# Adaptive-norm transformer block: the modulation's row sums by quarters of the output columns, its first weights in two loads, and angle tables spread by another engine

## The chip, the cores and the metric

The kernel runs on one core of one Trainium2 chip. A core has five engines with instruction streams of their own: TensorE (PE, matmuls; its weight loads are listed as PEld), VectorE (DVE), ScalarE (ACT), GpSimd (POOL) and SyncE (SP, which here issues most DMAs). They meet through semaphores. Matmul results land in PSUM, all else in SBUF. The metric is the device time of one execution in microseconds, the median over repeated runs.

## The reference, cut to what matters

```python
mod = (_silu(c) @ wmod).reshape(2, 6, 1, -1)          # c is 2 x 512, wmod 512 x 3072
sa, ca, ga, sb, cb, gb = (mod[:, k] for k in range(6))
ga, gb = signs * max(abs, 0.25)
h = _layernorm(x) * (1 + ca) + sa                     # x is 2 x 1024 x 512
x = x + ga * attention(h)                             # 16 heads, rotary angles, causal softmax
h = _layernorm(x) * (1 + cb) + sb
x = x + gb * ffn(h)                                   # hidden width 2048
```

The modulation is six vectors of 512 numbers for each of the two batch entries. It needs the whole of `wmod`, 6 MB; its first third, `sa` and `ca`, is needed before the first projection. The rotary tables are cosines and sines of 1024 positions and 16 frequencies.

## The kernel before, in words

The order of every engine's work is written out by hand; each engine has one function, and nothing reorders it. Work goes by token tiles of 128 rows (16 tiles: 8 for each batch entry), and projections by groups of 4 tiles. f32 products that need precision are made of three matmuls of rounded parts: a value is copied into a high part (the rounded type f32r), and the rest, value minus high part, is its low part.

**The front, up to about 40 us.** SP issues the loads in this order (L500 to L514): `c`, x tiles 0 and 1, the first third of the modulation weights (`wmod_a`, 2 MB, one load), the two angle tables, x tiles 2 and 3, the q, k and v weights (`wqkv`, three loads of 1 MB), x tiles 4 and 5; then, once PE has read the first modulation weights, the second third of them, and further x tiles as buffers come free.

DVE normalises tiles (`norm1`, L1298): statistics (L1285, L1288), the root on ACT (`std_of`, L1003), the reciprocal (L1293), and subtraction and scaling into `xn` (L1295). PE transposes each tile in four 128x128 pieces (`transpose_xn`, L649, line L656). The modulation is applied to the transposed tiles in PSUM, by ACT for tile 0 (`modulate`, L1017) and by DVE for tiles 1 to 3 (`modulate_v`, L1311), which gives `h1`. ACT copies `h1` into its high part (`high_h`, L1026); the low part is subtracted by POOL for tiles 0 and 2 (`low_h`, L1667) and by DVE for tiles 1 and 3 (`low_v`, L1320). The wqkv weights are split likewise: the high part by ACT (`high_w`, L1049), the low part by DVE (`low_w`, L1328 and L1331).

**The modulation vectors.** `silu_c` holds silu(c) as four chunks of 32 columns, of which two are not zero (the two batch entries). `mod_row_sums(n)` (L631 to L639) makes, for each of two vectors and each of the four chunks of the 512 inputs, one f32 matmul of 512 output columns. The four chunks write to four different groups of 32 partitions of `wide[1]`, so that the four partial sums lie on different partitions. ACT copies all 128 x 1024 of it to `mod_rows` (`take_rows`, L1035). `mod_columns(n)` (L641 to L647) makes 8 matmuls with pieces of 128 columns of `mod_rows` as weights and `sel`, a 128 x 2 matrix of ones and zeros, as the moving operand: this adds the four partial sums and turns the result so that the 512 features lie on partitions, as the transposed tiles need it. DVE adds one to `ca` and writes both to `modcol` (L1439), after which `mod_done` is raised. The three thirds of the weights go through this one after another: n = 1 in the front, n = 2 and n = 3 amid the projections (L831 to L836; row sums in rounds 1 and 4, columns in rounds 2 and 5).

**The angle tables.** They arrive as 128 positions x 8 tiles x 32 columns with every frequency twice. DVE takes every second column and repeats it into 32 columns for each tile (`cos_x`, `sin_x`, L1432). PE turns them (`turn_table`, L764 to L771): for each of 4 tiles, four f32 matmuls with the identity as the moving operand write four equal copies to the four groups of 32 partitions. ACT copies the result from PSUM (`take_table`, L1054).

**PE's order in the front** (L773 to L837): transposes of tiles 0 and 1, row sums, columns, transposes of tiles 2 and 3, a wait for `mod_done`, the first half of the cosine table, the first half of the sine table (after tile 0 is modulated, whose bank it takes), then the projections (`project_qk`, L673; `project_v`, L690) in rounds. Round 0 holds the other half of the tables too. The first projection waits for the high parts of tiles 0 and 1 and of the q and k weights; its third part waits for both POOL's and both of DVE's low parts.

**ACT's order** (L1056 to L1073): roots of tiles 0 and 1, the copy of the row sums, roots of tiles 2 and 3, the high part of the first wqkv weights, modulation of tile 0, high parts of tiles 0 to 3, two table halves, the rest of the weights.

**DVE's order** (L1424 to L1449): `sel`, tiles 0 and 1, the two table copies, tiles 2 and 3, `modcol`, modulation of tiles 1 to 3, the low part of the first wqkv weights, low parts of tiles 1 and 3, tile 4, the low parts of the other weights.

**POOL's order**: constants, then the low parts of tiles 0 and 2 (L1680), then the low parts of the rounds.

The attention and the FFN behind the projections are not touched by the change. In the FFN POOL subtracts low parts (L1795) while DVE adds and subtracts weights (`sum_w`, L1508 to L1513). POOL's `high_wo` (L1724) is a plain copy of 128x512 into f32r.

## Time and profile before

| what | value |
|---|---|
| median of 3 runs | 1017.44 us (1016.49 to 1018.39) |
| the profiled execution's own time | 1019.48 us |
| its span in the profile | 1017.7 us |
| PE, DVE, ACT, POOL busy, share of the span | 98%, 69%, 43%, 43% |

Every time in the profile counts from the start of the span of that one execution. Busy time of PE is modelled, so 98% does not mean that PE runs at its peak. In a list of instructions a row gives the start, the duration, the engine and line of the code, what is written and read with sizes, the number of instructions merged, and in brackets the idle time before it with what ended it. The chain of waits goes back from the last instruction to what released each step.

### The profile page before, as it was taken

Reading aid. Unit: us, or ns where it says so; the run is one execution under the profiler, and the core shown is the slowest. Engines: PE = TensorE matmul, PEld = TensorE weight load, DVE = VectorE, ACT = ScalarE, POOL = GpSimd, SP = SyncE. Lnnn points to the kernel's source line nnn. Section 1 sums busy time; section 2 is a strip of 40 time slices with the busy share of each in tenths; the row PEclk is TensorE's granted clock in tenths of the full one; section 3 lists DMA queues with packets and bytes.
Section 4 is the critical chain, followed back from the end, with each engine's and each line's share of the span. In section 5 each row is a group of like instructions: output and inputs, shape, how many; then the busy total and the mean of one; then the engine's idle time right before and its main releaser. Section 6 shows DMA issues by size and latency. Waiting matters only on the chain.

```text
span 1017.7 us, 13654 instructions
## 1 busy us (share of the span) xinstructions
PE 994.7 (98%) x4793; PEld 729.6 (72%) x4793; DVE 706.6 (69%) x1483; ACT 441.0 (43%) x797; POOL 433.0 (43%) x334
## 2 busy tenths in 40 slices
PE   5999999999999999999999999999999999999998
PEld 3787888655555555554887888888888888888887
DVE  4856677576776676771699987787988555566655
ACT  3543432555655555557464445555432222221220
POOL 1243444243332253333257765566683333323341
PEclk9999999999999999999999999999999999999999
DMA  9363665456465466434524355342474543344312
GB/s 349 116 213 119 179 187 167 128 119 144 96 130 116 102 141 136 99 79 126 169 74 181 138 207 207 144 177 111 190 287 178 185 163 104 138 166 166 132 55 82
DMA packets 40003, 152.67 MB, mean 150 GB/s; under 512 B 8560, under 2 KB 9344, under 8 KB 30848
## 3 DMA queue, kind: packets, MB, share of 16 engines
q1 hardware_dynamic: 32192, 96.23, 28.8%
q10 hardware_dynamic: 7744, 55.58, 18.9%
q8 instruction: 38, 0.62, 0.3%
q14 instruction: 29, 0.24, 0.1%
HBM read 96.74 MB, written 50.47 MB: 145 GB/s over the span
## 4 chain that ended last, share of the span: by engine, by line
PE 82%; DVE 7%; DMA 4%; POOL 3%; issue 3%; ACT 1%; SPq 0%; DVEq 0%; POOLq 0%; ACTq 0%
PE bank L958 15%; PE bank L757 12%; PE wide L958 11%; PE bank L977 9%; PE wide L977 9%; PE wide L673 6%; PE wide L734 5%; PE wide L709 4%; PE bank L690 3%; PE bank L734 2%; PE bank L709 2%; DMA wmod_sb<-wmod_a_dram 1%; DMA qk_scr<-roped_lo 1%; DMA dens<-x_cols 1%; PE wide L637 1%
## 5 line engine op out<-in xcount | busy, mean ns | idle before, releaser
L958 PE MATMUL bank<-x_op,w_op 128*128 128x512 f32 x768 | 180.8, 390 | 0.9 <-DVE hidden L1591 0.7
L958 PEld LDWEIGHTS bank<-x_op,w_op 128*128 128x128 f32 x768 | 143.5, 188 | 31.9 <-issue 1.8
L1099 ACT ACTIVATE probs<-wide 128x512 f32<-128x512 f32 x194 | 109.1, 600 | 77.6 <-PE wide L734 75.3
L757 PE MATMUL bank<-probs,v_all 128*33 128x512 f32 (+3 forms) x768 | 137.8, 490 | 0.0
L958 PE MATMUL wide<-x_op,w_op 128*128 128x512 f32 x576 | 135.8, 389 | 0.0
L1795 POOL TENSOR_TENSOR hid_lo<-hidden,hid_hi 128x1024 fp32r<-128x1024 f32 x32 | 79.5, 2485 | 124.7 <-ACT hid_hi L1196 124.7
L1709 POOL TENSOR_SCALAR_AFFINE_SELECT probs<-probs 128x512 f32<-128x512 f32 (+1 forms) x80 | 44.0, 550 | 195.7 <-ACT probs L1099 195.7
L958 PEld LDWEIGHTS wide<-x_op,w_op 128*128 128x128 f32 x576 | 108.0, 188 | 22.5 <-issue 0.2
L1388 DVE CUSTOM_DVE_ANT_0 wide<-wide,mask 128x384 f32<-128x384 f32 (+3 forms) x172 | 82.8, 490 | 44.4 <-PE wide L709 44.1
L757 PEld LDWEIGHTS bank<-probs,v_all 128*33 128x33 f32 x768 | 38.3, 110 | 60.1 <-issue 34.8
L734 PE MATMUL wide<-qk 98*128 98x512 f32 (+3 forms) x242 | 77.3, 376 | 2.8 <-DVE negmax L1391 1.6
L1196 ACT ACTIVATE hid_hi<-hidden 128x1024 fp32r<-128x1024 f32 x32 | 33.7, 1057 | 102.0 <-PE bank L977 66.5
L709 PE MATMUL wide<-qk 96*128 96x512 f32 (+2 forms) x240 | 74.1, 345 | 0.6 <-DVE negmax L1388 0.6
L1786 POOL TENSOR_TENSOR dn_st<-dn_st,gates 128x512 f32<-128x512 f32 x32 | 40.8, 1296 | 73.6 <-DMA dn_st<-wffn_dram 73.6
L1673 POOL TENSOR_TENSOR roped_lo<-turn,roped_hi 128x512 fp32r<-128x512 f32 x32 | 41.7, 1318 | 71.0 <-ACT roped_hi L1031 71.0
L1099 ACT ACTIVATE probs<-bank 128x512 f32<-128x512 f32 x94 | 56.2, 601 | 35.2 <-PE bank L734 32.9
L734 PEld LDWEIGHTS wide<-qk 98*128 98x128 f32 x242 | 42.0, 189 | 38.9 <-issue 25.5
L977 PE MATMUL bank<-w_dn,hid_hi 128*128 128x512 f32 x256 | 68.5, 389 | 0.0
L977 PE MATMUL wide<-w_dn,hid_hi 128*128 128x512 f32 x256 | 68.4, 389 | 0.0
L1391 DVE TENSOR_REDUCE negmax<-wide 128x1 f32<-128x512 f32 x83 | 57.0, 687 | 13.0 <-PE wide L709 13.0
L1597 DVE TENSOR_TENSOR x_res<-bank,x_res 128x512 f32<-128x512 f32 x64 | 42.9, 686 | 24.9 <-PE bank L977 24.9
L977 PEld LDWEIGHTS bank<-w_dn,hid_hi 128*128 128x128 f32 x256 | 48.0, 188 | 10.3 <-issue 0.4
(186 smaller groups left out, 1902.9 us busy)
## 6 DMA issues: line engine op xcount, KB each, us to landing
w_scr<-w_op ACTq DMA_DIRECT2D x16, 1792.0 KB, 6.4
w_op<-w_scr SPq DMA_DIRECT2D x16, 1792.0 KB, 7.5
qk<-qk_scr ACTq DMA_DIRECT2D x42, 512.0 KB, 8.2
qk_scr<-roped_hi SPq DMA_DIRECT2D x32, 256.0 KB
qk_scr<-roped_lo SPq DMA_DIRECT2D x32, 256.0 KB
dn_st<-wffn_dram SPq DMA_DIRECT2D x16, 512.0 KB, 3.9
gu_st<-wffn_dram SPq DMA_DIRECT2D x7, 1024.0 KB, 5.5
x_t<-x_dram SPq DMA_DIRECT2D x16, 256.0 KB, 10.2
```

Of the source, the lines that this page charges most:

```text
L673: inst = nc.tensor.matmul(qk_bank[k % 2][:, tok], ww[:, w0:w0 + 2 * P - 1:2], a[c % 2][:, f * TC + tok.start:f * TC + tok.stop], start=(n ...
L709: nc.tensor.matmul(ring_bank(pair, k)[:, 0:width], stack(pair)[0:3 * DH, q0:q0 + P], stack(pair)[0:3 * DH, c0:c0 + width], start=True, sto ...
L734: inst = nc.tensor.matmul(exp_bank(slot, u)[:, c:c + width], tile[0:3 * DH + 2, k0:k0 + P], tile[0:3 * DH + 2, u * S + q0:u * S + q0 + wid ...
L757: inst = nc.tensor.matmul(bank[half][64 * u:64 * u + DH + 1, q:q + width], v_all[:, v0:v0 + DH + 1], probs[slot % NPB][:, u * TC + c:u * T ...
L958: inst = nc.tensor.matmul(ps_bank(product_bank(m, k)), w_cols(m, wp, w, 1)[:, f * P:(f + 1) * P], x_op[x][:, (2 * xp + f) * TC:(2 * xp + f ...
L977: inst = nc.tensor.matmul(ps_bank(down_bank(k, t)), a[spare(u)][k][:, m * TC + t * P:m * TC + (t + 1) * P], w_dn[spare(u)][part][:, m * D: ...
L1099: nc.scalar.activation(probs[slot % NPB][:, u * TC:(u + 1) * TC], exp_bank(slot, u), ACT.Exp).then_inc(exp_done, 1)
L1388: nc.vector.tensor_tensor_reduce(ps, ps, mask[:, TC - width:TC], -1.0, -MASKED, ALU.add, ALU.min, dst).then_inc(ring_read, 1)
L1391: nc.vector.tensor_reduce(dst, ps, AX.X, ALU.max, negate=True).then_inc(ring_read, 1)
L1597: nc.vector.tensor_tensor(tile, ps_bank(down_bank(k, t)), tile, ALU.add).then_inc(res_done, 1)
L1709: pool.affine_select(out=blocks, in_=blocks, compare_op=ALU.is_ge, fill=0.0, base=0, pattern=[[0, 2], [0, n], [1, P]], channel_multiplier= ...
L1795: pool.tensor_tensor(hid_lo[spare(u)][k][:, :], hidden[k][:, :], hid_hi[spare(u)][k][:, :].bitcast(F32), ALU.subtract).then_inc(hid_lo_don ...
```

## The change

The row sums are made by quarters of the 1024 output columns: each of the four groups of 32 partitions holds 256 output columns, and the four chunks of the inputs add up in PSUM. `mod_rows` is then 128 x 256, and two matmuls with eight moving columns, picked from the identity, give the columns; `sel` and its semaphore go. The first third of the modulation weights is loaded in two halves (chunks 0 and 1, then 2 and 3) with x tiles 2 and 3 between them, and the angle tables after both. PE's order becomes: tiles 0 and 1, half of the row sums, tile 2, the other half, tile 3, columns, tables; the first row sums lie in `wide[0]`, so the first table half no longer waits for `mod_done`. ACT copies the row sums after the roots of all four tiles, and the first wqkv weights after the modulation of tile 0. The table copies go from DVE to POOL, with each frequency pair repeated over 128 columns, in four copies (two for each half of the tables); PE then turns each tile's table by one transpose.

```diff
+MG = 2 * D // 4
...
-        cos_x = sb("cos_x", NI * DH, F32, 18 * KB)
-        sin_x = sb("sin_x", NI * DH, F32, 19 * KB)
+        cos_x = sb("cos_x", NI * P, F32, 28 * KB)
+        sin_x = sb("sin_x", NI * P, F32, 186 * KB)
...
-        mod_rows = sb("mod_rows", 2 * D, F32, 60 * KB)
+        mod_rows = sb("mod_rows", MG, F32, 60 * KB)
...
+        def mod_bank(n):
+            return wide[0] if n == 1 else wide[1]
...
+            def load_mod_first(k):
+                view = "p (s f d) -> p s f d"
+                sp.dma_start(wmod_sb[:, :].rearrange(view, s=2, f=NF)[:, :, 2 * k:2 * k + 2, :],
+                             wmod_a.rearrange(view, s=2, f=NF)[:, :, 2 * k:2 * k + 2, :]).then_inc(wmod_first[k], 16)
...
-            sp.dma_start(wmod_sb[:, :], wmod_a[:, :]).then_inc(wmod_in, 16)
+            load_mod_first(0)
+            load_x(2)
+            load_x(3)
+            load_mod_first(1)
             sp.dma_start(cos_sb[:, :], cos[:, NI * DH:2 * NI * DH]).then_inc(cos_in, 16)
             sp.dma_start(sin_sb[:, :], sin[:, NI * DH:2 * NI * DH]).then_inc(cos_in, 16)
-            load_x(2)
-            load_x(3)
...
-            def mod_row_sums(n):
-
-                pe.wait_ge(wmod_in, 16 * n)
-                for kk in range(2):
-                    for f in range(NF):
-                        w0 = (kk * NF + f) * D
-                        inst = nc.tensor.matmul(wide[1][32 * f:32 * (f + 1), kk * D:(kk + 1) * D], silu_c[:, 32 * f:32 * (f + 1)],
-                                                wmod_sb[:, w0:w0 + D], start=True, stop=True)
-                inst.then_inc(rows_mm, 1)
+            def mod_row_sums(n, chunks=range(NF)):
+
+                for f in chunks:
+                    if n > 1 and f == 0:
+                        pe.wait_ge(wmod_in, 16 * (n - 1))
+                    if n == 1 and f % 2 == 0:
+                        pe.wait_ge(wmod_first[f // 2], 16)
+                    for g in range(4):
+                        w0 = (g // 2 * NF + f) * D + g % 2 * MG
+                        inst = nc.tensor.matmul(mod_bank(n)[32 * g:32 * (g + 1), 0:MG], silu_c[:, 32 * f:32 * (f + 1)],
+                                                wmod_sb[:, w0:w0 + MG], start=(f == 0), stop=(f == NF - 1))
+                if chunks[-1] == NF - 1:
+                    inst.then_inc(rows_mm, 1)
...
                 pe.wait_ge(rows_out, n)
-                for o in range(2 * NF):
-                    inst = nc.tensor.matmul(wide[1][:, o * B:(o + 1) * B], mod_rows[:, o * P:(o + 1) * P], sel[:, :],
-                                            start=True, stop=True)
+                cols = mod_bank(n)[:, 0:2 * NF * B].rearrange("p (g j b) -> p j g b", g=4, j=2)
+                rows_of = ident[:, :].rearrange("p (g r) -> p g r", r=32)[:, :, 0:B]
+                for j in range(2):
+                    inst = nc.tensor.matmul(cols[:, j], mod_rows[:, j * P:(j + 1) * P], rows_of, start=True, stop=True)
...
-                    x0 = (h * TPC + t) * DH
-                    for r in range(4):
-                        inst = nc.tensor.matmul(table_halves[w][h][32 * r:32 * (r + 1), t * P:(t + 1) * P], tile[:, x0:x0 + DH],
-                                                ident[:, :], start=True, stop=True)
+                    x0 = (h * TPC + t) * P
+                    inst = nc.tensor.transpose(table_halves[w][h][:, t * P:(t + 1) * P], tile[:, x0:x0 + P], ident[:, :])
...
             transpose_xn(0)
             transpose_xn(1)
-            mod_row_sums(1)
-            pe.wait_ge(sel_done, 1)
+            mod_row_sums(1, range(2))
+            transpose_xn(2)
+            mod_row_sums(1, range(2, NF))
+            transpose_xn(3)
             mod_columns(1)
-            transpose_xn(2)
-            transpose_xn(3)
             pe.wait_ge(table_x, 2)
-            pe.wait_ge(mod_done, 1)
             turn_table(0, 0)
...
                 if st == 0:
+                    pe.wait_ge(table_x, 4)
                     turn_table(0, 1)
...
-                nc.scalar.activation(mod_rows[:, :], wide[1][:, :], ACT.Copy).then_inc(rows_out, 1)
+                nc.scalar.activation(mod_rows[:, :], mod_bank(n)[:, 0:MG], ACT.Copy).then_inc(rows_out, 1)
...
                 std_of(i % 2, i + 1)
-                if i == 1:
-                    take_rows(1)
-            high_w(0)
+            take_rows(1)
             act.wait_ge(mod_done, 1)
             modulate(0)
+            high_w(0)
             high_h(0)
...
-            nc.vector.tensor_reduce(sel[:, :], ident[:, :].rearrange("p (f r) -> p r f", r=32)[:, 0:B, :], AX.X, ALU.add
-                                    ).then_inc(sel_done, 1)
             norm1(0)
             norm1(1)
-            dve.wait_ge(cos_in, 32)
-            for tile, table in ((cos_x, cos_sb), (sin_x, sin_sb)):
-                src = table[:, :].rearrange("p (t j e) -> p t j e", t=NI, e=2)[:, :, :, 1]
-                nc.vector.tensor_copy(tile[:, :].rearrange("p (t u j) -> p t u j", t=NI, u=2),
-                                      src.unsqueeze(2).broadcast_to([P, NI, 2, DH // 2])).then_inc(table_x, 1)
...
+            def spread_tables(h):
+                for tile, table in ((cos_x, cos_sb), (sin_x, sin_sb)):
+                    src = table[:, :].rearrange("p (t j e) -> p t j e", t=NI, e=2)[:, h * TPC:(h + 1) * TPC, :, 1]
+                    pool.tensor_copy(tile[:, h * TPC * P:(h + 1) * TPC * P].rearrange("p (t r j) -> p t r j", t=TPC, j=DH // 2),
+                                    src.unsqueeze(2).broadcast_to([P, TPC, 2 * P // DH, DH // 2])).then_inc(table_x, 1)
+
+            pool.wait_ge(cos_in, 32)
+            spread_tables(0)
+            spread_tables(1)
             low_h(0)
             low_h(2)
```

## Rows read from the trace of the kernel before

**Rows 1.** The page, busy time of each engine (us, share of the span, instructions).

```profile
PE 994.7 (98%) x4793; PEld 729.6 (72%) x4793; DVE 706.6 (69%) x1483; ACT 441.0 (43%) x797; POOL 433.0 (43%) x334
```

**Rows 2.** The chain of waits in order of time, 0 to 47 us: start, duration, step.

```profile
2.20 11.17 DMA wmod_sb<-wmod_a_dram
...
13.41 3.68 PE wide L637 x16
...
17.11 1.03 ACT mod_rows L1035
...
18.28 3.56 PE wide L645 x16
...
22.14 0.70 DVE h L1311 x2
...
28.98 1.28 DVE h_lo L1320 x2
...
34.50 2.29 DVE wqkv_lo L1331
...
40.66 5.83 PE wide L673 x24
```

**Rows 3.** The chain further on: the second row sums and columns.

```profile
49.66 1.85 PE wide L637 x16
...
60.49 1.68 PE wide L645 x16
```

**Rows 4.** Stretches: window, length, busy by engine, granted clock, DMA share, GB/s.

```profile
0.00:11.90 11.90, 2.20 (x8) 1.43 (x8) 3.25 (x9) 3.36 (x5) 2.15 (x12) 1.00 0.77 260
13.40:17.10 3.70, 3.64 (x16) 0.59 (x16) 1.37 (x4) 0.00 (x0) 0.00 (x0) 1.00 1.03 427
24.00:40.00 16.00, 14.38 (x176) 11.41 (x168) 14.34 (x22) 9.82 (x17) 2.52 (x2) 1.00 0.38 142
```

**Rows 5.** Instructions in order of time, PE's transposes and table turnings.

```profile
9.92 1.12 PE L656 MATMUL bank<-ident,xn 128*128 128x128 f32 x4 [0.86 <-DVE xn L1295]
...
23.56 1.85 PE L769 MATMUL wide<-ident,cos_x 128*32 128x128 f32 x32
...
25.23 1.05 PE L769 MATMUL bank<-ident,sin_x 128*32 128x128 f32 x32
...
39.73 0.60 PE L656 MATMUL bank<-ident,xn 128*128 128x128 f32 x4
```

**Rows 6.** Instructions in order of time, DVE's first work on tile 2.

```profile
14.84 0.69 DVE L1285 BATCH_NORM_STATS2 stat<-x_t 128x6 f32<-128x512 f32 x1 [0.28 <-DMA x_t<-x_dram]
```

**Rows 7.** Instructions in order of time, DVE, ACT and POOL in the front.

```profile
7.73 0.69 DVE L1285 BATCH_NORM_STATS2 stat<-x_t 128x6 f32<-128x512 f32 x1
...
9.31 0.55 DVE L1295 TENSOR_SCALAR xn<-x_t,mv,rstd 128x512 f32<-128x512 f32 x1
...
20.34 1.89 ACT L1049 ACTIVATE wqkv_hi<-wqkv_st 128x2048 fp32r<-128x2048 f32 x1
...
22.14 1.50 ACT L1017 ACTIVATE h<-bank,modcol 128x128 f32<-128x128 f32 x4
...
24.39 1.28 POOL L1667 TENSOR_TENSOR h_lo<-h,h_hi 128x512 fp32r<-128x512 f32 x1 [21.38 <-ACT h_hi L1026]
...
25.98 3.09 DVE L1328 SCALAR_TENSOR_TENSOR wqkv_lo<-wqkv_st,wqkv_hi 128x2048 fp32r<-128x2048 f32 x1
...
32.29 2.29 DVE L1331 TENSOR_TENSOR wqkv_lo<-wqkv_st,wqkv_hi 128x2048 fp32r<-128x2048 f32 x1
```

**Rows 8.** Line 1724, POOL: durations min/median/max in ns, first and last start.

```profile
L1724 POOL CAST wo_hi<-wo_st x8: 599/609/614, 205.7 to 414.4; 128x512 fp32r<-128x512 f32 x8
```

**Rows 9.** Instructions in order of time in the FFN, POOL beside DVE.

```profile
552.91 2.40 POOL L1795 TENSOR_TENSOR hid_lo<-hidden,hid_hi 128x1024 fp32r<-128x1024 f32 x1 [1.92 <-ACT hid_hi L1196]
...
552.59 0.42 DVE L1509 TENSOR_TENSOR w_sum<-gu_early 128x256 f32<-128x256 f32 x1
553.04 2.55 DVE L1511 TENSOR_TENSOR w_sum<-w_sum,gu_early 128x256 f32<-128x256 f32 x1
```

More of the change, by code:

```diff
@@ L195, in adaln_block @@
         mask = keep("mask", TC, BF16)
-        sel = keep("sel", B)
         gates = keep("gates", 2 * B * D)
@@ L297, in adaln_block @@
         table_x, table_t, table_out = sem("table_x"), sem("table_t"), sem("table_out")
-        sel_done, rows_mm, rows_out = sem("sel_done"), sem("rows_mm"), sem("rows_out")
+        rows_mm, rows_out = sem("rows_mm"), sem("rows_out")
+        wmod_first = [sem(f"wmod_first{k}") for k in range(2)]
         hv_done, lv_done = sem("hv_done"), sem("lv_done")
@@ L1436, in _ @@
             dve.wait_ge(mod_mm, 1)
-            ps_kinds = wide[1][:, 0:2 * NF * B].rearrange("p (k n) -> p k n", k=2)
+            ps_kinds = mod_bank(1)[:, 0:2 * NF * B].rearrange("p (k n) -> p k n", k=2)
             for kind in (SA, CA):
```

## The prediction

> **What bounds the kernel now.** The page comes first: TensorE (PE) is busy for 994.7 us of a span of 1017.7 us [rows 1]. So there are two places to save: where PE stands idle, and work that PE itself does in its dense stretches. The chain of waits in order of time shows both. Ahead of 40 us it runs over PE only in part [rows 2]: the first modulation weights land at 13.37 us, the row sums follow to 17.09, ScalarE (ACT) copies them to 18.14, the column products end at 21.84, two tiny VectorE (DVE) operations follow, and at 22.14 DVE and ACT begin to apply the modulation. I call this moment M. From M to 40.66 the chain is DVE's, with short steps of ACT between; PE waits for it. From 40.66 PE works without a gap, and two more pairs of row sums and column products lie in the chain itself, 1.85 and 1.68 us each [rows 3] (one pair is shown; the other, alike, stands 30 us later). So an earlier M counts one for one as long as DVE's path behind M keeps its length, and a shorter operation in a later pair counts in full.
>
> **A warning about pace.** The granted clock reads 1.00 in every stretch, its upper level of 2.4 GHz [rows 4]. Yet four transposes take 1.12 us at 9.9 us and 0.60 at 39.7, and of two equal table turnings the one at 23.56 takes 1.85 us and the one at 25.23 takes 1.05 [rows 5]. The ratio is that of 1.2 to 2.4 GHz, so I cost PE's work ahead of about 25 us at the early pace and the rest at the late one, whatever the column says.
>
> **The second and third pairs.** The column products go from 8 matmuls (16 records; an f32 matmul leaves two) to 2 (4 records), each with 8 output columns instead of 2, for which I add nothing: the loads of 128 by 128 weights are what repeats. So 1.68 becomes 0.42, a gain of 1.26. The row sums keep their columns but go from 8 matmuls of 512 to 16 of 256, four side by side on different partitions as before. By the rows a group of four records of 512 columns takes 1.85 / 4 = 0.46 us [rows 3], and one of 128 columns 1.05 / 8 = 0.13 [rows 5]; a group of 256 lies between at 0.24, eight of them at 1.93. The bounds are 1.85 (proportional) and 2.10 (two groups of 128 each), so the loss is 0.08, at most 0.25. Two pairs give 2 x 1.18 = 2.35 us, at least 2.0, at most 2.5. ACT's copy of the rows falls to a quarter of its columns too; no step of the chain waits for it there, so it counts nothing.
>
> **M in the front.** Each load is taken to land where the same number of bytes landed before. Ahead of the end of the second half of the weights are now two pairs of x tiles and all of the weights, 3.15 MB; before, those bytes were through when x tile 2 landed, and DVE started on it, having waited, at 14.84 [rows 6]. So the second half lands at 14.8, 1.4 later than the whole did. That is the upper end that a row gives; by bytes moved (260 GB/s over the first 11.9 us, 3.1 MB [rows 4]) they had passed by 12.1, which is the lower end. I take 14.8, since it is a landing and not a rate. Tile 2 has 1.31 MB less ahead than before, 3.1 us at 427 GB/s [rows 4], and lands at 11.7. A tile's statistics, root and scaling take DVE and ACT from 7.73 to 9.86, 2.13 us [rows 7], so tile 2 is ready at 13.8 and tile 3 at 15.95. PE: half of the row sums when tile 1 is turned (done before 14 in any case); tile 2's transposes, which now stand in front of the second half, 13.8 to 14.9; the other half of the row sums, 3.68 / 2 = 1.84, to 16.75; tile 3's transposes, 1.12, to 17.9, with ACT's smaller copy beside them (1.03 for four times the columns [rows 2]); columns, 3.56 / 4 = 0.89, to 18.75; the two DVE operations, 0.3. M comes at 19.05 instead of 22.14: 3.1 us. With the lower landing, tile 2's 2.13 us behind tile 1's end decides instead (ready at 12.0) and M is 17.25, a gain of 4.9.
>
> The moves that I cost at nothing: DVE's two table copies and its small reduction go, but DVE stood waiting for tile 2 there [rows 6]. POOL's four copies of 128x512 start when the tables land (0.26 MB behind the weights, 15.4); the nearest row is a POOL cast of that size at 0.61 [rows 8], the far one POOL's subtraction at 1.28 [rows 7]. They end between 17.9 and 20.5. PE wants the first two at 18.75 (ready at 16.6 to 18.0), and POOL's next work is at M + 4.1 = 23.1. A copy could hold up tile 3's scaling on DVE, see the next part, but PE wants tile 3 only at 16.75, 0.8 later. Turning a table by 4 transposes instead of 16 matmuls is shorter (0.60 against 1.05 at the late pace [rows 5]), beside DVE's path. SP issues one load more and the wqkv loads have the same bytes ahead; ACT read the first of them at 20.34, before M + 1.5 = 20.55 [rows 7]. The next modulation load waits for row sums that end 0.3 us sooner.
>
> **What the front gives back.** On ACT the 1.89 us copy of the first wqkv weights [rows 7] moves from ahead of M to behind the first tile's modulation (1.50). Queued behind it are the four copies of the modulated tiles, and behind those POOL's two subtractions and PE's first projection. POOL started at 24.39, M + 2.25; now at about M + 4.1. DVE's own subtraction of the weights starts at M + 3.84 (25.98). In the trace these two do not run together: DVE's took 3.09 us while POOL was at work, its like 2.29 alone [rows 7], and in the FFN a DVE operation on two tiles took 2.55 us instead of 0.42 and was let go about 0.14 before the end of POOL's record [rows 9]. So if they take turns, DVE 2.29, POOL 1.15, DVE 0.64, POOL 1.15, DVE 0.64 follow one another from M + 3.84 and end at M + 9.7, where before the same work ended at 28.98 + 1.28, M + 8.1 [rows 2]. That is a loss of 1.6, at most 1.85 with full records. If they don't collide, the 0.80 of waiting goes and the bound is a gain of 0.8. I take 1.6. Whichever comes first at M + 4, the sum of the turns is alike.
>
> The rows show POOL in possession and DVE waiting. The Trainium skill, "SBUF — State Buffer", section "Who interferes with whom", says that whoever issues first holds the shared port pair for the whole instruction; by that rule POOL waits just as fully, and the sum would be the one taken. By the rows alone the bound of no loss stays open.
>
> **Sum.** 3.1 - 1.6 + 2.35 = 3.9 us. The profiled execution took 1019.48 us around its span of 1017.7; it would take 1015.6. The median of the runs is 1017.44, 2.0 below it, so I forecast 1013.5.
>
> **Rivals.** (a) No collision, or the early pace ends sooner: front 3.1, later 2.35, together 5.45, or 1012.0; with tile 3's transposes and the columns at the late pace another 0.95, 1011.0. For it: the two engines meet within 0.3 us, so a small shift rearranges them. Against it: both need the same stretch.
> (b) PE becomes the bound of the front. After M PE has less to do and then stands idle about 2 us until ACT has copied two tiles, at M + 4.6. From there to the V projection, which waits for DVE until M + 14.6 (34.50 + 2.29 [rows 2]) + 1.6, PE has the worth of 24 full matmuls (5.83 at the late pace [rows 2]) and three groups of four transposes (1.8): 7.6 us, which fit. At the early pace throughout they are 15.1 and end at M + 19.7, 3.5 behind DVE: the sum shrinks to 0.4, or 1017.0, no change. The same result comes if the second half lands at 17.9 or later; half of either gives about 1015.3. The Trainium skill, "TensorE: Matmul & The Clock Gate", section "What's actually happening", says that the idle array is the throttled one and that activity releases it; that speaks for this rival, and the time would be the 1017.0 worked out above.
> (c) Slower: POOL's copies. They stand in front of POOL's subtractions, which PE and DVE wait for. From 15.4 to M + 4.1 there are 7.7 us for four copies, 1.9 each; above that they decide, and at 1.9 + 3.9 / 4 = 2.9 each the gain is gone. At 4 us each the kernel would take about 1022. The nearest row, 0.61, is far below, but it reads no stride and repeats nothing.
> (d) The split does nothing, because the first half lands with the second. Then the row sums run undivided after 14.8 and M moves by up to 1.8: 1015.3, inside the range.
>
> **How the numbers follow.** The forecast 0.50; (a) 0.25; (b) and (d) 0.18; (c) 0.07. A measurement of this kernel tells 0.2%, 2.0 us, from no change, so faster means below 1015.4: the forecast without its tail 0.45, (a) 0.25, the mild part of (b) and (d) 0.07, 0.77 in all. Same: 0.05 of the forecast, 0.10 of (b) and (d), 0.02 of (c), 0.17. Slower: 0.05 of (c) and 0.01 of (b), 0.06. The range runs from 1010.3, (a) with an earlier landing, to 1016.0, in the middle of (b).
>
> **What would show it.** Right: the weights' second half lands near 14.8, M near 19; POOL's first subtraction starts nearly 2 us later behind M and DVE's three subtractions spread to M + 9.7; the column products take 0.4 us and the row sums 1.9 at the later places; PE is dense from about 39.2. Wrong: M at 21 or later; DVE's subtractions ending at M + 8 or before; POOL copies above 1.9 us each; PE, not DVE, last ahead of the V projection; later row sums at 2.1 or more.

## The result and the profile after

The changed kernel takes 1010.16 us (median of 6 runs, 1007.61 to 1011.53); the kernel before, in 6 runs beside it, 1017.70 (1016.47 to 1019.77). The ratio is 0.9924, with a 95% interval of 0.9906 to 0.9942: it is faster by 7.5 us. I forecast 1013.5, with a range of 1010.3 to 1016.0; the median lies just below it. The sign was right; the gain is almost twice the 3.9 us of the sum. The profiled execution shown here took 1007.61 us around a span of 1005.9. It is the fastest of the six, while the profiled execution of before, 1019.48, is slower than five of its six, so the two traces side by side show 12 us where the medians show 7.5. The experiments have to say which part of that belongs to the change.

Page of the changed kernel, busy time of each engine (us, share of the span, instructions):

```profile
PE 986.2 (98%) x4693; PEld 724.7 (72%) x4693; DVE 706.4 (70%) x1480; ACT 439.4 (44%) x797; POOL 439.1 (44%) x338
```

TensorE (PE) is busy 8.5 us less than before [rows 1], with 100 records fewer. POOL has gained 6 us and four instructions, the copies of the tables, and stays far from the bound; half of the 6 us is one instruction that waits, shown below.

The chain of waits in order of time, changed kernel (start, duration, step):

```profile
2.93 6.94 DMA x_t<-x_dram
...
13.78 1.00 DVE xn_first L1307
...
14.82 0.66 PE bank L671 x4
15.48 0.36 PE wide L661 x4
...
16.14 0.18 ACT h L1030
...
17.68 1.91 ACT wqkv_hi L1062
...
22.64 1.79 ACT wqkv_hi L1062
...
28.26 2.28 DVE wqkv_lo L1343
...
34.25 5.86 PE wide L688 x24
...
43.30 1.86 PE wide L650 x32
...
54.12 0.35 PE wide L661 x4
```

Three things differ from [rows 2, 3]. The front no longer hangs on the modulation weights: its chain runs through x tile 2, landed at 9.87, then VectorE's (DVE's) work on tiles 2 and 3. M is 16.14, and PE is dense from 34.25 instead of 40.66. And the second pair reads 1.86 and 0.35 us instead of 1.85 and 1.68; the third, 29 us later, reads the same.

Instructions in order of time in the front, changed kernel (start, duration, engine and line, operation, with the idle time before and its releaser in brackets):

```profile
12.46 0.67 PE L671 MATMUL bank<-ident,xn_first 128*128 128x128 f32 x4
...
13.16 1.07 PE L650 MATMUL wide<-wmod_sb,silu_c 128*32 128x256 f32 x16
...
13.78 0.99 DVE L1307 TENSOR_SCALAR xn_first<-x_t,mv,rstd 128x512 f32<-128x512 f32 x1
13.85 0.63 POOL L1688 COPY cos_x<-cos_sb 128x512 f32<-128x512 f32 x1 [10.83 <-DMA sin_sb<-sin_dram]
...
16.14 1.51 ACT L1030 ACTIVATE h<-bank,modcol 128x128 f32<-128x128 f32 x4 [1.45 <-DVE modcol L1444]
...
19.97 2.28 DVE L1340 SCALAR_TENSOR_TENSOR wqkv_lo<-wqkv_st,wqkv_hi 128x2048 fp32r<-128x2048 f32 x1
20.19 4.42 POOL L1672 TENSOR_TENSOR h_lo<-h,h_hi 128x512 fp32r<-128x512 f32 x1 [3.77 <-ACT h_hi L1039]
...
20.77 3.75 PE L688 MATMUL wide<-h_hi,wqkv_hi 128*128 128x256 f32 x16 [2.42 <-ACT h_hi L1039]
...
22.17 0.68 DVE L1332 TENSOR_TENSOR h_lo<-h,h_hi 128x512 fp32r<-128x512 f32 x1
...
22.77 0.69 DVE L1332 TENSOR_TENSOR h_lo<-h_first,h_hi 128x512 fp32r<-128x512 f32 x1
...
23.38 0.68 DVE L1297 BATCH_NORM_STATS2 stat<-x_t 128x6 f32<-128x512 f32 x1
...
24.56 1.29 POOL L1672 TENSOR_TENSOR h_lo<-h_first,h_hi 128x512 fp32r<-128x512 f32 x1
...
25.02 1.11 DVE L1307 TENSOR_SCALAR xn<-x_t,mv,rstd 128x512 f32<-128x512 f32 x1
...
25.91 0.89 PEld L688 LDWEIGHTS wide<-h_lo,wqkv_hi 128*128 128x128 f32 x4 [0.40 <-POOL h_lo L1672]
...
27.06 0.60 PE L783 MATMUL wide<-ident,cos_x 128*128 128x128 f32 x4
```

The collision of DVE and POOL behind M is there, as forecast, but it goes otherwise. DVE came first, by 0.22 us, and ran its three subtractions one behind the other at full speed: 2.28, 0.68 and 0.69, to 23.46, or M + 7.3. POOL's first subtraction took 4.42 instead of 1.28, 1.15 of it behind the end of DVE's last. So POOL paid, and DVE did not; PE, which needs both, waited 0.40 us for POOL. They did not take turns. The chain above runs over ACT from M to the root of tile 4, at 24.42: its copies end at 24.44, and DVE's statistics are through at 24.38, so ACT with the moved copy and DVE arrive together. Behind that DVE sets the end. All five pieces are through at 25.85, M + 9.7, just where the prediction had them; but the last two are POOL's.

Stretches of the changed kernel (window, length, busy time of PE, PE's weight loads, DVE, ScalarE (ACT) and POOL, granted clock, DMA share, GB/s):

```profile
17.10:20.70 3.60, 0.66 (x4) 0.42 (x4) 3.60 (x11) 3.57 (x6) 0.51 (x1) 0.81 0.99 405
20.70:24.30 3.60, 3.53 (x16) 3.56 (x17) 3.46 (x5) 3.60 (x5) 3.60 (x1) 0.50 1.10 451
```

PE stands almost idle for the first of them, and in the second its granted clock is 0.50, which is the 1.2 GHz level: the 16 matmuls take 3.75 us. Rival (b) named this idle time. DVE and ACT are busy throughout, though, and PE's delay stays beside them.

### The profile page after: what moved, and what is told of

The parts are those of the page before. It is cut to its first block, busy times and chain, and to the rows that moved or that the text cites. A ratio compares the mean times of both kernels' runs of the same rounds, so it can differ in the third digit from the quotient of the medians.

```text
span 1005.9 us, 13455 instructions
## 1 busy us (share of the span) xinstructions
PE 986.2 (98%) x4693; PEld 724.7 (72%) x4693; DVE 706.4 (70%) x1480; ACT 439.4 (44%) x797; POOL 439.1 (44%) x338
## 4 chain that ended last, share of the span: by engine, by line
PE 82%; DVE 6%; DMA 3%; POOL 3%; issue 3%; ACT 2%; SPq 0%; DVEq 0%; POOLq 0%; ACTq 0%
PE bank L971 16%; PE bank L772 12%; PE wide L971 12%; PE bank L990 9%; PE wide L990 9%; PE wide L688 6%; PE wide L749 5%; PE wide L724 4%; PE bank L705 4%; PE bank L749 2%; PE bank L724 2%; DMA qk_scr<-roped_lo 1%; DMA dens<-x_cols 1%; DMA x_t<-x_dram 1%; DMA o_rec<-rec_scr 1%
```

## The experiments

In these, a gain "by the ratio" is 1 minus the ratio, times 1017 us. By the same working the change itself is worth 7.7 us, 5.9 to 9.6.

**Only the split.** Kernel before, the first weights in two loads, one behind the other; PE waits for both.

```diff
-            sp.dma_start(wmod_sb[:, :], wmod_a[:, :]).then_inc(wmod_in, 16)
+            load_mod_first(0)
+            load_mod_first(1)
...
-                pe.wait_ge(wmod_in, 16 * n)
+                pe.wait_ge(wmod_in, 16 * (n + 1))
```

> The kernel before, with the first modulation weights in two loads back to back and nothing else changed. M is the start of ACT's modulation (before 22.14, after 16.14), the dense start is the first stretch of 24 projection matmuls without a wait (before 40.66, after 34.25). Theory (the order of the loads matters, not the splitting): the weights are complete at 13.4 us within 0.3, M at 22.1, time as before within 1 us. Rival (a load in halves lets everything behind it land sooner): the weights are complete at 11.7 to 12.2, x tile 2 at 13.1, M at 20.4 to 21.0, time 1.2 to 1.7 us below before.

Measured: 1019.01 us, ratio 1.0016 (1.0006 to 1.0026). The row sums began at 13.88 and PE was dense from 40.99. Two loads alone land nothing sooner; what they buy is the place for tiles 2 and 3 between them. The kernel is 1.6 us slower by the ratio, more than the 1 us that I allowed; in its one profile the stretch from M to the dense start is 0.84 longer than in the first trace of before, with the two engines in another order (see "The copy ahead again").

**Only the quarters.** Kernel before, with row sums by quarters and two column products in all three pairs; loads, table copies and ACT's order stay.

```diff
+                for f in range(NF):
+                    for g in range(4):
+                        w0 = (g // 2 * NF + f) * D + g % 2 * MG
+                        inst = nc.tensor.matmul(wide[1][32 * g:32 * (g + 1), 0:MG], silu_c[:, 32 * f:32 * (f + 1)],
+                                                wmod_sb[:, w0:w0 + MG], start=(f == 0), stop=(f == NF - 1))
...
+                cols = wide[1][:, 0:2 * NF * B].rearrange("p (g j b) -> p j g b", g=4, j=2)
+                for j in range(2):
+                    inst = nc.tensor.matmul(cols[:, j], mod_rows[:, j * P:(j + 1) * P], rows_of, start=True, stop=True)
```

> The kernel before, with only the row sums by quarters, the copy of a quarter of the columns and the two column products, for all three pairs. Theory: the two later pairs give 1.33 each, 2.66 together; in the front DVE's normalisation of tile 3, which ended at 21.3 in the kernel before, holds M at 20.7 to 21.3, so the front gives 1.0 to 1.4 and the time falls by 3.7 to 4.1 us. Rival (the front is bound by the row sums and columns alone): M at 17.5 to 18.9, time 6 us or more below before.

Measured: 1013.61 us, ratio 0.9959 (0.9945 to 0.9974), a gain of 4.2 by the ratio. Instructions in order of time in this kernel:

```profile
19.76 0.55 DVE L1296 TENSOR_SCALAR xn_first<-x_t,mv,rstd 128x512 f32<-128x512 f32 x1
...
20.49 1.36 DVE L1312 TENSOR_SCALAR h<-bank,modcol 128x128 f32<-128x128 f32 x4
```

Here tile 3's scaling ends at 20.3, and only then does DVE apply the modulation: the shorter columns in the front buy little as long as the tiles come behind the weights. PE is dense from 39.19. The table below shows the gain to lie behind that point.

**The old loads.** Changed kernel, the first weights in one load, tiles 2 and 3 behind the tables again.

```diff
-            load_mod_first(0)
-            load_x(2)
-            load_x(3)
-            load_mod_first(1)
+            sp.dma_start(wmod_sb[:, :], wmod_a[:, :]).then_inc(wmod_first[0], 16)
...
+            load_x(2)
+            load_x(3)
```

> The kernel after, with the first modulation weights in one load and x tiles 2 and 3 behind the tables, as before. Theory (tiles 2 and 3 set M, because each needs 2.13 us after its landing and tile 3 comes last): tile 2 lands near 14.7, tile 3 is normalised at 19.0, M at 20.2 to 20.6, the dense start near 38.5, time 4 us above after. Rival (the quarters and the shorter column products make the front's gain, the order of loads little): M at 17.5 or before, time within 1.5 us of after.

Measured: 1012.37 us, ratio 0.9951 (0.9934 to 0.9968): 2.7 less gain than the change by the ratios. The profiled execution was an early one: the weights were through at 10.80 and tile 2 at 12.25, each earlier than in the trace of before [rows 2, 6]. M was 18.96 and the dense start 37.10. The result lies between the theory's price and the rival's, and it is the first sign that one execution's landing times stand for no other's.

**How far an execution varies.** Three kernels without an edit: the kernel before once more and the changed one twice more, one profile each.

> The kernel before, unchanged, for a second profiled execution. Theory: M within 1 us of 22.14 and the dense start 18.5 us behind it, since only the landings of the loads differ between executions. Rival (the front of the first profile was an exception): M below 21 or above 23.5.

> The kernel after, unchanged, for a second profiled execution. Theory (the first profile fell on an execution whose loads landed early): the second half of the weights lands at 14.5 to 15.5, M at 17.7 to 19.6, the dense start 18.1 us behind it. Rival (the first profile is the rule): M within 0.5 us of 16.14.

> The kernel after, unchanged, for a third profiled execution. Theory and rival as for the second: M at 17.7 to 19.6 and the dense start 18.1 us behind it, or M within 0.5 us of 16.14.

Measured: 1019.70, 1009.58 and 1011.97 us. M was 20.50 in the kernel before (22.14 in its first trace), and 16.97 and 18.60 in the changed one (16.14 in its first). The dense start follows M in each: 39.01, then 35.09 and 36.72. So M is not a property of the code to within 2 us. My own first expectation, M within 1 us of 22.14, missed for that reason, and 16.97 lies in neither of the two ranges that I gave for the second profile of the changed kernel. Instructions in order of time, third profile of the changed kernel:

```profile
13.61 1.12 PE L671 MATMUL bank<-ident,xn_first 128*128 128x128 f32 x4 [0.82 <-DVE xn_first L1307]
14.65 1.94 PE L650 MATMUL wide<-wmod_sb,silu_c 128*32 128x256 f32 x16
...
18.60 1.50 ACT L1030 ACTIVATE h<-bank,modcol 128x128 f32<-128x128 f32 x4 [1.56 <-DVE modcol L1444]
...
22.65 4.42 POOL L1672 TENSOR_TENSOR h_lo<-h,h_hi 128x512 fp32r<-128x512 f32 x1 [4.86 <-ACT h_hi L1039]
```

Two things set M. One is the landing: tile 2 was ready for DVE at 10.00 in the first profile, 11.17 in the second and 11.35 in this one. The other is PE's pace: the second half of the row sums took 1.07 us in the first two profiles and 1.94 here. Behind M all three are alike to 0.01 us, with the same 4.42 on POOL.

**Only ACT's order.** Kernel before, the copy of the first wqkv weights moved behind the first tile's modulation.

```diff
-            high_w(0)
             act.wait_ge(mod_done, 1)
             modulate(0)
+            high_w(0)
             high_h(0)
```

> The kernel before, with ACT's copy of the first wqkv weights moved behind the modulation of tile 0 and nothing else. M is the start of DVE's modulation, the dense start the first stretch of 24 projection matmuls without a wait. Theory (the copy behind the modulation lets DVE's subtraction come ahead of POOL's, and DVE then runs three instructions in a row while POOL waits): DVE's subtraction of the weights takes 2.3 us instead of 3.09, POOL's first takes over 4 us, the dense start is 18.1 us behind M instead of 18.5, time as before or 0.4 us below. Rival (the prediction's step: turns one by one): the dense start is 20.1 us behind M, time 1.6 us above before.

Measured: 1016.97 us, ratio 1.0004 (0.9992 to 1.0016). Instructions in order of time in this kernel:

```profile
18.88 1.50 ACT L1017 ACTIVATE h<-bank,modcol 128x128 f32<-128x128 f32 x4 [1.04 <-DVE modcol L1439]
...
22.72 2.29 DVE L1328 SCALAR_TENSOR_TENSOR wqkv_lo<-wqkv_st,wqkv_hi 128x2048 fp32r<-128x2048 f32 x1
22.93 4.41 POOL L1667 TENSOR_TENSOR h_lo<-h,h_hi 128x512 fp32r<-128x512 f32 x1 [19.93 <-ACT h_hi L1026]
...
28.62 1.21 PE L673 MATMUL wide<-h_lo,wqkv_hi 128*128 128x512 f32 x4 [2.00 <-POOL h_lo L1667]
...
29.77 1.08 PE L769 MATMUL wide<-ident,cos_x 128*32 128x128 f32 x32
```

Again DVE is first and POOL is stretched to 4.41. PE is dense from 37.70, M + 18.8 (the theory said 18.1, the prediction's own step 20.1). DVE's last subtraction starts at 28.77, M + 9.9, as in the changed kernel, but here PE is last: it waits 2.00 for POOL, and from 28.62 to the dense start the chain of waits runs over PE alone. Two table turnings of 1.01 each lie in it, which take 0.60 each in the changed kernel (27.06 and 29.80 there). With the short ones, by an estimate from these rows, PE would be ready at M + 18.0, just ahead of DVE's 18.1. So the moved copy does not cost the 1.6 us that I put on it, and alone it gives nothing that can be measured in the median either; the short turnings, which the prediction counted at nothing, have to come with it.

**The copy ahead again.** The reverse in the changed kernel: `high_w(0)` in front of the wait for `mod_done`.

```diff
             take_rows(1)
+            high_w(0)
             act.wait_ge(mod_done, 1)
             modulate(0)
-            high_w(0)
```

> The kernel after, with ACT's copy of the first wqkv weights ahead of the modulation of tile 0, as before. Theory: the weights land at 16.3, so ACT starts the modulation at 18.2 instead of 16.14; DVE's part of M stays at 16.1 and its path hardly feels it, the dense start is within 0.6 us of 34.25, time as after or up to 0.6 us above. Rival (the copy behind the modulation costs what the prediction charged for it, 1.6 us): the dense start 1 to 1.6 us earlier.

Measured: 1012.08 us, ratio 0.9960 (0.9947 to 0.9974), 3.7 less gain than the change by the ratios. Two edits further below that leave the front nearly as it is ("A gap for POOL" and "PE kept busy") were timed beside the same runs of the kernel before, 1009.75 and 1010.46; against them it is 1.6 to 2.3. Instructions in order of time in this kernel:

```profile
21.75 1.28 POOL L1672 TENSOR_TENSOR h_lo<-h,h_hi 128x512 fp32r<-128x512 f32 x1 [3.92 <-ACT h_hi L1039]
...
22.39 2.78 DVE L1340 SCALAR_TENSOR_TENSOR wqkv_lo<-wqkv_st,wqkv_hi 128x2048 fp32r<-128x2048 f32 x1
22.98 3.35 POOL L1672 TENSOR_TENSOR h_lo<-h_first,h_hi 128x512 fp32r<-128x512 f32 x1
...
25.10 1.78 DVE L1332 TENSOR_TENSOR h_lo<-h,h_hi 128x512 fp32r<-128x512 f32 x1
```

Now POOL is first with its first subtraction and loses nothing there. DVE waits 0.5 in its own first, and 1.1 in its second, as POOL's second gets in between. ACT begins the modulation 0.96 behind DVE (19.51 against 18.55). The dense start is M + 19.16, 1.05 more than the change, where the theory had at most 0.6. With M this early the copy is in the way ahead of M; with the M of before, it was not.

So turns, as the prediction had them, do occur. In this run, in "Only the split" and in "Only the quarters" POOL's first subtraction comes ahead of DVE's, and in all three POOL's second (3.35) gets in between DVE's first and its second (1.78 or 1.79), though these two follow each other as closely as in the change. The dense starts are 19.16, 19.36 and 18.70 behind M. Where DVE's comes first, in the change and six more profiles, DVE runs all three. Why POOL gets in between in the one case and not in the other, no run here shows.

**Who comes first.** Changed kernel; DVE waits for POOL's first subtraction ahead of its own.

```diff
             modulate_v(3)
+            dve.wait_ge(lo_done, 1)
             low_w(0)
```

> The kernel after, with DVE's subtraction of the first wqkv weights held back until POOL has done its first subtraction. Theory (DVE keeps the shared access to SBUF as long as its instructions follow one another, and it was ahead of POOL in the kernel after, so POOL waited and DVE did not): now DVE waits, its subtraction starts 1.3 to 2.5 us later than 3.83 us behind M, the dense start moves from 34.25 to 35.5 to 36.7, time 1.3 to 2.5 us above after. Rival (the two take turns one by one, as the prediction had it, so that the sum is alike whoever comes first): the dense start within 0.3 us of 34.25.

Measured: 1013.13 us, ratio 0.9969 (0.9956 to 0.9982), 4.6 less gain than the change by the ratios, and 2.7 to 3.4 us above the same two edits. Instructions in order of time in this kernel:

```profile
23.69 1.28 POOL L1673 TENSOR_TENSOR h_lo<-h,h_hi 128x512 fp32r<-128x512 f32 x1 [4.92 <-ACT h_hi L1039]
...
24.92 1.28 POOL L1673 TENSOR_TENSOR h_lo<-h_first,h_hi 128x512 fp32r<-128x512 f32 x1
25.00 3.35 DVE L1340 SCALAR_TENSOR_TENSOR wqkv_lo<-wqkv_st,wqkv_hi 128x2048 fp32r<-128x2048 f32 x1 [1.45 <-POOL h_lo L1673]
```

With the order turned round POOL takes 1.28 twice and DVE pays: 1.45 of waiting, and 3.35 instead of 2.28. The dense start is M + 20.32, 2.2 later than in the change, within the theory's 1.3 to 2.5. My prediction assumed that the sum of the turns is the same whoever comes first. It is not the sum that counts: the path is DVE's, and it is DVE that waits here.

**A gap for POOL.** Changed kernel, tile 4's statistics pulled in between DVE's subtractions.

```diff
             low_w(0)
+            dve.wait_ge(x_in[4], 16)
+            moments(x_t[4][:, :], 0, 5)
             low_v(1)
```

> The kernel after, with DVE's statistics of tile 4, which read one tile, between its subtraction of the weights and its two subtractions of the tiles. Theory (POOL gets in only where DVE's next instruction does not read two tiles): POOL's first subtraction takes 3.2 us instead of 4.42 and ends near 23.4, the dense start is at 33.3 to 34.3, time 0 to 1 us below after. Rival (turns one by one): POOL's first subtraction ends there too, but its second comes between DVE's two, and the dense start is 0.2 to 0.5 us later than 34.25.

Measured: 1009.75 us, ratio 0.9931 (0.9914 to 0.9948), no different from the change. Instructions in order of time in this kernel:

```profile
21.59 2.28 DVE L1340 SCALAR_TENSOR_TENSOR wqkv_lo<-wqkv_st,wqkv_hi 128x2048 fp32r<-128x2048 f32 x1
21.80 3.21 POOL L1675 TENSOR_TENSOR h_lo<-h,h_hi 128x512 fp32r<-128x512 f32 x1 [3.37 <-ACT h_hi L1039]
...
24.24 0.69 DVE L1297 BATCH_NORM_STATS2 stat<-x_t 128x6 f32<-128x512 f32 x1 [0.36 <-DMA x_t<-x_dram]
...
25.17 1.64 DVE L1332 TENSOR_TENSOR h_lo<-h,h_hi 128x512 fp32r<-128x512 f32 x1
```

POOL gets on when DVE's subtraction is through, at 23.87: 3.21 instead of 4.42, as the theory had it, and then DVE's next subtraction waits (1.64 instead of 0.68). DVE stands 0.36 us there for tile 4 before its statistics, so this run can't tell the idle time from the one-operand instruction; that statistics and POOL's subtraction run beside each other is shown by the changed kernel, at 23.46 to 24.06. The dense start is M + 18.44, 0.3 later than in the change, which is the rival's price; the 0.36 wait is in that.

**PE kept busy.** Changed kernel with 28 spare transposes, 8 behind the cosine table and 20 behind the sine table; they write to a part of a bank that nothing reads.

```diff
             turn_table(0, 0)
+            for _ in range(8):
+                nc.tensor.transpose(wide[0][:, TC:TC + P], ident[:, :], ident[:, :])
...
             turn_table(1, 0)
+            for _ in range(20):
+                nc.tensor.transpose(wide[0][:, TC:TC + P], ident[:, :], ident[:, :])
```

> The kernel after, with 8 and 20 transposes of the identity, whose results nobody reads, in PE's two waits ahead of the first projection. Theory (PE's pace there is beside DVE's path): the 16 first matmuls take 2.2 to 2.4 us instead of 3.75, the dense start stays within 0.3 us of 34.25, time as after within 1 us. Rival (PE at the early pace is the bound of the front): the dense start is over 1 us earlier.

Measured: 1010.46 us, ratio 0.9943 (0.9929 to 0.9958), no better than the change. Instructions in order of time in this kernel:

```profile
22.70 2.19 PE L688 MATMUL wide<-h_hi,wqkv_hi 128*128 128x256 f32 x16 [0.23 <-ACT h_hi L1043]
```

The clock stays at 1.00 from 17 us on, and the 16 matmuls fall from 3.75 to 2.19. PE then waits 1.98 us for POOL, and the dense start is M + 18.09. PE's pace behind M is covered whole.

**The table copies out of the way.** Changed kernel; POOL waits for tile 3's scaling before it spreads the tables.

```diff
             pool.wait_ge(cos_in, 32)
+            pool.wait_ge(xn_done, 4)
             spread_tables(0)
```

> The kernel after, with POOL's table copies held back until DVE has normalised tile 3. Theory (POOL's first copy held up tile 3's scaling, which took 0.99 us instead of 0.55, and tile 3 sets M): the scaling takes 0.55, M is at 15.7, the dense start at 33.8, time 0.4 us below after. Rival (the tables then come late for PE and what was won is lost): M at 15.7 but the dense start at 34.2 or later.

Measured: 1010.02 us, ratio 0.9926 (0.9909 to 0.9943), the same as the change. Tile 3's scaling took 0.55 again instead of 0.99, so the cost was seen and removed, but it decides M only where DVE is last: in this execution PE, at the early pace, was last, with M at 18.36. Neither M at 15.7 nor a dense start at 33.8 or 34.2 came, as I had counted both from the first profile. The scaling doesn't show in the time.

**Where the gain lies.** The start of PE's dense work splits the span into a front and a rest. (M is taken where the first of DVE and ACT begins.) Every kernel with quarters is in the lower part; the edits of the experiments touch the front alone.

```
us                             M      dense start   M to dense   rest of the span
before                         22.14     40.66         18.52         977.0
before again                   20.50     39.01         18.51         978.9
split only                     21.63     40.99         19.36         976.9
ACT's order only               18.88     37.70         18.82         975.5

quarters only                  20.49     39.19         18.70         972.8
old loads                      18.96     37.10         18.14         973.5
copy ahead again               18.55     37.71         19.16         971.8
POOL first                     19.63     39.95         20.32         973.2
after, three profiles   16.14 to 18.60  34.25 to 36.72  18.11 to 18.12  971.7 to 973.5
gap, PE busy, late spread  17.75 to 18.36  36.16 to 36.47  18.09 to 18.44  972.6 to 973.5
```

The rest is 977.1 in the mean of the first four and 972.8 in the mean of the ten with quarters. Of these 4.3 us the two pairs give 2.64 (twice 1.68 - 0.35, less 0.01 on the sums). The other 1.7 comes with the quarters alone too, and not with an early front: "ACT's order only" and "copy ahead again" start their dense work within 0.01 us of each other and differ by 3.7 in the rest. Most of it lies in attention. Stretches of these two kernels, PE alone (window, length, PE busy, granted clock, DMA share, GB/s); ACT's order only:

```profile
340.00:360.00 20.00, 18.57 (x93) 1.00 0.58 131
...
400.00:570.00 170.00, 169.41 (x826) 1.00 0.44 131
```

Copy ahead again:

```profile
340.00:360.00 20.00, 19.68 (x101) 1.00 0.63 142
...
400.00:570.00 170.00, 169.73 (x826) 1.00 0.42 130
```

In the mean over all of either sort, the four without quarters and the ten with, PE is busy 18.73 and 19.44 us of the first window, and 169.00 and 169.65 of the second: 1.4 of the 1.7. Counted by places in the work it comes out alike. From the dense start, DVE's first row maximum of attention comes 2.8 us sooner with the quarters in the mean, the 251st of its 400 instructions on row maxima 2.4, the 301st 3.8, and the FFN's first weight sum 4.1; what follows adds 0.2. Between the 251st and the 301st the kernel before again has a wait of PE of 1.4 us. The profile infers a row maximum as its releaser; the rows say that it is another. Instructions in order of time, before again:

```profile
352.43 0.69 DVE L1391 TENSOR_REDUCE negmax<-wide 128x1 f32<-128x512 f32 x1
...
353.72 0.47 PE L734 MATMUL wide<-qk 98*128 98x512 f32 x1 [1.43 <-DVE negmax L1391]
```

The same two in "Copy ahead again", where PE hardly waits:

```profile
347.31 0.47 PE L749 MATMUL wide<-qk 98*128 98x512 f32 x1
...
347.40 0.69 DVE L1403 TENSOR_REDUCE negmax<-wide 128x1 f32<-128x512 f32 x1
```

There the matmul starts ahead of that reduction, so it does not need it. It opens the second pass over the scores of a pair of heads, and the code has it wait for `m_in` too: the landing of a small load (16 KB) by which SP puts the row maxima of the pair into `qk`. In the traces' semaphore updates this landing is complete at 353.63 and at 347.22, and PE starts 0.09 behind it in both. The load was issued at 348.37 and 343.34, so it took 5.3 and 3.9 us. It is the tenth of sixteen such loads; it took 4.5 to 5.4 us in the four profiles without quarters and 3.4 to 4.4 in the ten with. PE's waits for all sixteen add up to 1.8 us in the mean of the four and 0.75 in the mean of the ten, 1.0 of the 1.7. The other 0.7 has no place that these rows show. Nothing in that code is changed. Why this load mostly lands faster when the work comes 2.6 us sooner, the traces don't say, and no run here moves it alone: that stays open.

## Why the prediction was right or wrong

**Second and third pairs: right, a little small.** Columns 0.35 (I said 0.42) and row sums 1.86 (1.93) give 2.64 where I had 2.35 and at most 2.5. Sums of 256 columns cost as their columns do, the lower bound of that term; the interpolation between the shapes was the wrong pick, by 0.07 a pair.

**M: the mechanism right, the number one of several.** Tile 2 ahead of the second half of the weights, and row sums in two halves, do what the prediction says. M was to be 19.05. In three profiles it was 16.14, 16.97 and 18.60; over all eight profiles of kernels that have the change's loads it runs from 16.14 to 19.63 (POOL first). Tile 2 landed at 9.9 to 11.4 in the three instead of 11.7. And of the early pace, which I put on PE throughout, the first profile shows only the half ahead of 12 us: transposes 0.67 instead of 1.12, row sums 1.07 instead of 1.84. The prediction had this as the stronger half of rival (a). The other error is in the reference: 22.14 was a late front, and the same code also gave 20.50. With 20.50 and the middle profile, 16.97, the gain at M is 3.5; with the two first traces it would be 6.0. My 3.1 is at the low side, and one profile of before could not have told me so.

**What the front gives back: the step that failed.** I took 1.6 us of loss from M to the dense start, with DVE and POOL in turns. Measured: 18.52 and 18.51 before, 18.11 to 18.12 after, which is a gain of 0.4; the prediction itself named subtractions that end at M + 8 or before as the sign against it. I argued that it makes no difference which of the two comes first, and priced five turns. The trace shows DVE first and three subtractions in a row before POOL gets on. DVE ends at M + 7.3, the 0.8 earlier that I had named as the bound; 0.56 of it goes again, for tile 4's scaling stands beside POOL's second subtraction (1.11 instead of 0.55), and 0.2 comes back further on. The total of the turns was right, since POOL ends at M + 9.7; that DVE would come last of the five was wrong, and the path is DVE's, level with ACT's at tile 4's root. That order decides, and not the total, is shown by the run with POOL first: 2.2 us more. And the short table turnings, a term that I put at nothing beside DVE's path, are needed for the 0.4: with ACT's order only DVE comes first too, but PE with the long turnings is last and the dense start is at M + 18.82. The step was to lose 1.6 and gained 0.4; that is 2.0 of the 3.6 us by which the gain exceeds my sum. By the rule that I quoted from the Trainium skill, "SBUF — State Buffer", section "Who interferes with whom", the one who issues first holds the pair; 4.42 and 3.35 us in the two orders agree with it. The same section says that a VectorE instruction with one SBUF input, outside the modes that use both ports, does not contend, and that scalings of this kind can use both; the statistics took 0.68 beside POOL at 23.38, the scalings 0.99 and 1.11 instead of 0.55, which agrees.

**Rival (b): its premise came, its price didn't.** PE fell idle and its clock to 0.50, as the Trainium skill has it in "TensorE: Matmul & The Clock Gate", section "What's actually happening", for an idle array. That was to give 1017.0. With the clock held at 1.00 the dense start did not move (18.09 against 18.11), so it costs nothing here. PE's slow pace was over by 26 us, and I had let it run through to the V projection.

**Rival (c): fell.** POOL's copies took 0.61 to 0.93 us over nine profiles, where 1.9 was the point from which they decide. Their one effect is the 0.44 on tile 3's scaling in some executions, below what the time shows.

**Rivals (d) and (a).** The halves land apart (PE began them at 10.59 and 13.16), so (d) fell. Rival (a) comes nearest, with no loss behind M, part of the early pace gone, and 1011.0 us; but 1.7 of what makes up the gain came from a place that it doesn't name.

**Not foreseen.** Some 1.7 us behind the dense start, beyond the pairs, comes with the quarters; 1.0 of it is PE's wait for the loads of the row maxima, with its cause open, and 0.7 has no place. With typical values the parts are: 2.64 for the pairs, 1.7 behind them, 0.4 from M to the dense start, and the 2.8 that then remains of the 7.5 for M, inside the 1.9 to 4.4 by which the three profiles of the change lie ahead of 20.50. The last is by subtraction and not measured by itself.

## What to carry to other kernels

Where two engines want the same thing at once, ask which of them the path goes through and make that one issue first; the sum of their times says little. A front that waits for loads has a spread of its own, here over 2 us from one execution to the next, so read it from more than one profile before a landing time goes into a sum. Work on the always busy engine is the safe part of an estimate: two pairs of matmul groups gave all they were said to give. And the releaser that a profile names for a wait is inferred: look for the same instruction in a run where it doesn't wait, as the row maximum in attention shows.

## What was not expected of the hardware

POOL's 1.28 us subtraction took 4.42 beside three DVE instructions of 2.28, 0.68 and 0.69, that follow each other without a gap; no time for POOL was found between them, in all seven profiles with that order (4.41 to 4.43). With POOL's first subtraction ahead of DVE's, POOL's second did get in between two of the same DVE instructions, just as close to each other, in three profiles.

The same loads of the same code land 1.5 us apart in different profiles (tile 2 at 9.9 to 11.4 in the changed kernel).

The clock's column and the durations need not agree. In the third profile of the change the 16 matmuls at 23.23 took 3.75 us, the early pace, with 1.00 granted from 20.70 to 27.90; in the first they took the same 3.75 with 0.50. The durations are what the path feels.
